# Decay on the exponentials and maxima six heads ahead, in a fused four-layer kernel

## The edit

The decay is split. For the 128 x 128 blocks on the diagonal, decay and mask ("near") are still added to the scores, now by three products of the BF16 identity with BF16 tables that sum to the table. Off the diagonal ("far"), the exponentials are multiplied in place by delta ** -0.25: GpSimd takes the 384 columns of the first chunk, VectorE the 256 and 128 of the others. The value products wait for these. In both softmax layers the maxima are taken six heads ahead instead of five, the masked queries seven instead of six, the tile of maxima has two buffers, and two of the query and key projections come one head earlier. The setup loads and splits the new tables.

```diff
+FAR_AT = [(128, 384), (640, 256), (1152, 128)]
...
-AHEAD = 5
-MASK_AHEAD = 6
+AHEAD = 6
+MASK_AHEAD = 7
...
-QK_AT = {8: 0, 12: 1, 15: 2}
+QK_AT = {7: 0, 11: 1, 15: 2}
...
-        neg_max = sb("neg_max", [P, NB, 112], F32)
+        neg_max = sb("neg_max", [P, 2, NB, 112], F32)
...
@@ GpSimd
+            def far(k, h):
+                at, n = FAR_AT[0]
+                pool.wait_ge(s["probs"].sem, s["probs"].now(k, 3 * h + 1))
+                row = probs[:, h % RH, at:at + n]
+                pool.tensor_tensor(row, row, g["far"][:, 0:n], ALU.mult)\
+                    .then_inc(s["far0"].sem, 1)
...
                 for h in range(H):
+                    if power_law and b * H + h:
+                        far(b - (h == 0), (h - 1) % H)
                     hh = h + MASK_AHEAD
                     if b + hh // H < B:
                         masked(b + hh // H, hh % H)
...
                         if b + hh // H < B:
                             pool.wait_ge(s["qm"].sem, s["qm"].now(b, hh + 1))
+                        elif power_law:
+                            pool.wait_ge(s["far0"].sem, s["far0"].now(b, h))
...
+            if power_law:
+                far(B - 1, H - 1)
...
@@ VectorE
-                    dve.wait_ge(s["maxT"].sem, s["maxT"].now(k, h // 4))
+                    dve.wait_ge(s["maxT"].sem, s["maxT"].now(k, h // 4 - 1))
...
-                                                 ALU.min, neg_max[:, i, 96 + h:97 + h])\
+                                                 ALU.min, neg_max[:, h // 4 % 2, i, 96 + h:97 + h])\
...
+            def far(k, h, c):
+                at, n = FAR_AT[c]
+                dve.wait_ge(s["probs"].sem, s["probs"].now(k, 3 * h + c + 1))
+                row = probs[:, h % RH, at:at + n]
+                dve.tensor_tensor(row, row, g["far"][:, 0:n], ALU.mult)\
+                    .then_inc(s["far%d" % c].sem, 1)
...
                 for h in range(H):
                     hh = h + AHEAD
+                    if power_law and (cur if h else prev):
+                        for c in (1, 2):
+                            far(b - (h == 0), (h - 1) % H, c)
                     if cur if hh < H else nxt:
                         neg_maxima(b + hh // H, hh % H, hh // H)
...
@@ TensorE, scores
-                if not power_law:
-
-                    for c, at, n in ((0, 0, P), (1, 0, P), (2, P, 2 * P)):
-                        pe.wait_ge(s["probs"].sem, s["probs"].now(b, 3 * (h - 1) + c + 1))
-                        pe.matmul(bank[c][:, at:at + n], g["ident_bf"][:, :],
-                                  g["causal_k"][:, 0:n], start=True, stop=False,
-                                  skip_group_check=True)
+                for c, at, n in ((0, 0, P), (1, 0, P), (2, P, 2 * P)):
+                    pe.wait_ge(s["probs"].sem, s["probs"].now(b, 3 * (h - 1) + c + 1))
+                    for m, near in enumerate(g["near"] if power_law else (g["causal_k"],)):
+                        pe.matmul(bank[c][:, at:at + n], g["ident_bf"][:, :], near[:, 0:n],
+                                  start=m == 0, stop=False, skip_group_check=True)
                 for c, kb, lo, n in blocks:
...
-                if power_law:
-                    for c, kb, lo, n in blocks:
-
-                        at = 0 if kb == 3 else P
-                        pe.matmul(bank[c][:, lo:lo + n], g["ident_r"][:, :],
-                                  g["decay_hi"][:, at:at + n], start=False, stop=False,
-                                  skip_group_check=True)
-                        last = pe.matmul(bank[c][:, lo:lo + n], g["ident_r"][:, :],
-                                         g["decay_lo"][:, at:at + n], start=False, stop=True,
-                                         skip_group_check=True)
...
@@ TensorE, times_values
-                pe.wait_ge(s["probs"].sem, s["probs"].now(k, 3 * (4 * gr + 3) + c + 1))
+                if power_law and kb != 3:
+                    pe.wait_ge(s["far%d" % c].sem, s["far%d" % c].now(k, 4 * gr + 4))
+                else:
+                    pe.wait_ge(s["probs"].sem, s["probs"].now(k, 3 * (4 * gr + 3) + c + 1))
```

More of the change, by code:

```diff
@@ L323, in softmax_layer @@
         s = signals(sems, layer, qk_ps=8, qk_hi=8, qk_lo=8, qm=16, v_ps=1, v_f=1, vs=4,
-                    max_ps=48, neg_max=64, maxT=4, max_t=4, qm_max=16, s_ps=48, probs=48, pv=16,
+                    max_ps=48, neg_max=64, maxT=4, max_t=4, qm_max=16, s_ps=48, probs=48, far0=16, far1=16, far2=16, pv=16,
                     u_sb=4, uT_ps=4, den=4, o_tok=4, oT_ps=1, o_T=1, s_ps_out=1, s_tok=1, xnT_ps=1,
@@ L417, in _ @@
             fills = [(k4[96:P, :, :].bitcast(F32), 1.0), (qm[96:P, :, :].bitcast(F32), 0.0),
-                     (neg_max[:, :, :], 0.0), (scan[0][:, 0:16, :], 0.0), (scan[1][:, 0:16, :], 0.0),
+                     (neg_max[:, :, :, :], 0.0), (scan[0][:, 0:16, :], 0.0), (scan[1][:, 0:16, :], 0.0),
                      (vs[:, :, :, :, :], 0.0), (vs[:, :, :, :, HD:HD + 1], 1.0)]
@@ L1041, in transpose_max @@
                 for i in range(NB):
-                    last = pe.transpose(out[0:112, i * P:(i + 1) * P], neg_max[:, i, :],
+                    last = pe.transpose(out[0:112, i * P:(i + 1) * P], neg_max[:, gr % 2, i, :],
                                         g["ident"][:, :])
@@ L1058, in scores @@
                 for c, kb, lo, n in blocks:
-                    if power_law and kb != 2:
-                        pe.wait_ge(s["probs"].sem, s["probs"].now(b, 3 * (h - 1) + c + 1))
                     last = pe.matmul(bank[c][:, lo:lo + n], k4[:, gr, kb * P:(kb + 1) * P],
-                                     qm[:, h % QM, T - n:T], start=power_law and lo == 0,
-                                     stop=not power_law, skip_group_check=True)
-                    if not power_law and kb != 3:
+                                     qm[:, h % QM, T - n:T], start=False, stop=True,
@@ L1065, in scores @@
+                                     skip_group_check=True)
+                    if kb != 3:
                         last.then_inc(s["s_ps"].sem, 1)
-                if power_law:
-                    for c, kb, lo, n in blocks:
-                        at = 0 if kb == 3 else P
-                        pe.matmul(bank[c][:, lo:lo + n], g["ident_r"][:, :],
-                                  g["decay_hi"][:, at:at + n], start=False, stop=False,
-                                  skip_group_check=True)
-                        last = pe.matmul(bank[c][:, lo:lo + n], g["ident_r"][:, :],
-                                         g["decay_lo"][:, at:at + n], start=False, stop=True,
-                                         skip_group_check=True)
-                        if kb != 3:
-                            last.then_inc(s["s_ps"].sem, 1)
@@ L2085, in _, with decay_tables @@
                 linear_tensor_qkv(pe, s, m, b + 1, 0, bank)
-def decay_table():
+def decay_tables():
     k, q = np.arange(P)[:, None], np.arange(T)[None, :]
     delta = (q - k).astype(np.float64)
-    t = np.where(delta > 0, -0.25 * np.log(np.maximum(delta, 1.0)) * np.sqrt(HD), 0.0)
-    t = np.where(delta < 0, NEG, t)
-    return np.concatenate([np.zeros((P, P)), t], 1).astype(np.float32)
+    near = np.where(delta > 0, -0.25 * np.log(np.maximum(delta, 1.0)) * np.sqrt(HD), 0.0)
+    near = np.where(delta < 0, NEG, near)[:, 0:P]
+    far = np.maximum(delta, 1.0)[:, P:] ** -0.25
+    return np.concatenate([near, near], 1).astype(np.float32), far.astype(np.float32)
 def constants():
@@ L2120, in constants @@
         "l0_select": select.reshape(P, -1),
-        "c_decay": decay_table(),
+        "c_near": decay_tables()[0],
+        "c_far": decay_tables()[1],
         "c_tri": (p[:, None] <= p[None, :]).astype(np.float32),
@@ L2163, in load_constants @@
     g["y_rows"] = nc.dram_tensor("y_rows", (Y_ROWS + PADS, D), F32).ap()
-    g["decay_hi"] = sb("decay_hi", [P, P + T], F32R)
-    g["decay_lo"] = sb("decay_lo", [P, P + T], F32R)
+    g["far"] = sb("far", [P, T - P], F32)
+    g["near"] = [sb(f"near{n}", [P, 2 * P], BF16) for n in range(3)]
     with ExitStack() as tmp:
@@ L2168, in load_constants @@
         raw_tri = tmp.enter_context(nc.sbuf_tensor("raw_tri", [P, P], F32))
-        raw_dec = tmp.enter_context(nc.sbuf_tensor("raw_decay", [P, P + T], F32))
+        raw_dec = tmp.enter_context(nc.sbuf_tensor("raw_decay", [P, 2, 2 * P], F32))
         consts = nc.alloc_semaphore(name="consts")
@@ L2175, in load_constants @@
                  (raw[:, :], dram["c_causal_k"]), (g["head_mask"][:, :], dram["c_head_mask"]),
-                 (raw_dec[:, :], dram["c_decay"]), (raw_tri[:, :], dram["c_tri"]),
+                 (raw_dec[:, 0, :], dram["c_near"]), (g["far"][:, :], dram["c_far"]), (raw_tri[:, :], dram["c_tri"]),
                  (g["before"][:, :], dram["c_before"]), (tables[:, :], dram["c_tables"])]
@@ L2207, in _ @@
             dve.tensor_copy(g["causal_k"][:, :], raw[:, :])
```

(11 more changed lines are left out.)

## The program it belongs to

```python
def power_law_mask(n, decay_scale):            # decay_scale = 0.25
    delta = (i - j).astype(jnp.float32)
    decay = jnp.where(delta > 0, -decay_scale * jnp.log(jnp.maximum(delta, 1.0)), 0.0)
    return jnp.where(j > i, -jnp.inf, decay)
...
scores = jnp.einsum('bhnd,bhmd->bhnm', Q, K) / jnp.sqrt(jnp.float32(dk))
scores = scores + power_law_mask(N, DECAY_SCALE)[None, None]
attn = jax.nn.softmax(scores, axis=-1)
out = jnp.einsum('bhnm,bhmd->bhnd', attn, V)
```

## Where the time went without the edit

| what | value |
|---|---|
| time, median of 3 (lowest to highest) | 2608.64 us (2604.13 to 2610.21) |
| profiled execution: its own time, span of its trace | 2605.25 us, 2603.3 us |
| busy over the span: TensorE, VectorE, ScalarE, GpSimd | 2098.8, 1667.0, 1073.6, 1004.5 us |
| second softmax layer, 2250 to 2300 us: TensorE, VectorE, ScalarE, GpSimd busy | 44.10, 26.00, 22.30, 20.73 us |
| first softmax layer, 900 to 950 us: the same | 44.59, 33.76, 28.54, 27.95 us |
| granted TensorE clock: mean; in those two stretches | 0.906; 1.00 and 0.97 |

### One profiled run, no edit

How to read it: one execution, slowest core, us unless ns; L and a number is a source line. 1 busy time by engine, 2 the same in 40 slices (tenths; PEclk the granted TensorE clock), 3 DMA queues, 4 the chain that set the end, 5 groups by cost and what they waited for, 6 DMA issues and landing times. The chain is left out here.

```text
span 2603.3 us, 46545 instructions
## 1 busy us (share of the span) xinstructions
PE 2098.8 (81%) x12590; PEld 1609.6 (62%) x12591; DVE 1667.0 (64%) x4422; ACT 1073.6 (41%) x2211; POOL 1004.5 (39%) x1101
## 2 busy tenths in 40 slices
PE   3888878787688888889945777766898989898994
PEld 2565555554556656568944565645776666676994
DVE  5777777777776666764556777776555555554444
ACT  2333333333255555555532323221444444444663
POOL 2222323321345555453542334333434444342444
PEclk8998898889599999999976787875999999999997
DMA  7100000001000000002230000010000000000223
GB/s 254 67 0 0 0 0 0 0 0 45 35 10 10 11 9 10 10 11 68 75 99 14 0 0 0 0 53 35 8 11 7 10 7 10 7 10 21 65 71 124
DMA packets 43039, 76.06 MB, mean 29 GB/s; under 512 B 8950, under 2 KB 32374, under 8 KB 41974
## 3 DMA queue, kind: packets, MB, share of 16 engines
q1 hardware_dynamic: 29500, 52.97, 6.1%
q0 software_dynamic: 9216, 19.94, 2.3%
q10 hardware_dynamic: 4224, 2.10, 0.3%
HBM read 52.96 MB, written 35.00 MB: 34 GB/s over the span
## 5 line engine op out<-in xcount | busy, mean ns | idle before, releaser
L827 DVE CUSTOM_DVE_ANT_0 psum<-psum,causal_q 128x512 f32<-128x512 f32 (+3 forms) x1024 | 474.3, 522 | 301.7 <-PE psum L1033 275.8
L563 ACT ACTIVATE probs<-psum 128x384 f32<-128x384 f32 (+1 forms) x768 | 347.8, 526 | 241.0 <-PE psum L1073 158.9
L447 POOL TENSOR_SCALAR qm<-q,head_mask 16x512 fp32r<-16x512 f32 x256 | 175.3, 695 | 511.0 <-ACT q L542 275.2
L1033 PE MATMUL psum<-k,qm 96*128 96x256 f32 (+2 forms) x1024 | 235.1, 344 | 46.6 <-DVE neg_max L827 31.0
L494 POOL DMA_INDIRECT y_rows<-probs,to_row x160 | 154.5, 966 | 196.3 <-ACT probs L632 168.3
L1033 PEld LDWEIGHTS psum<-k,qm 96*128 96x128 f32 x1024 | 176.7, 194 | 84.2 <-issue 21.9
L1061 PE MATMUL psum<-qm,k 128*128 128x256 f32 (+2 forms) x1024 | 227.7, 344 | 0.0
L438 POOL TENSOR_SCALAR qm<-q,head_mask 96x512 fp32r<-96x512 f32 x256 | 178.7, 701 | 95.6 <-DVE q L795 81.6
L1061 PEld LDWEIGHTS psum<-qm,k 128*128 128x128 f32 x1024 | 174.4, 191 | 29.7 <-issue 15.4
L1090 PE MATMUL psum<-probs,vs 128*32 128x512 f32 (+3 forms) x2048 | 190.8, 446 | 0.0
L1523 ACT ACTIVATE silu<-psum 128x512 f32<-128x512 f32 x136 | 81.2, 597 | 224.4 <-PE psum L165 222.7
(11 more groups left out here) (264 smaller groups left out, 4886.0 us busy)
## 6 DMA issues: line engine op xcount, KB each, us to landing
xs<-sorted SPq DMA_DIRECT2D x84, 144.0 KB
probs<-y_rows SPq DMA_DIRECT2D x32, 256.0 KB, 4.2
wup<-l_wup SPq DMA_DIRECT2D x2, 2048.0 KB, 8.1
wdn<-l_wdn SPq DMA_DIRECT2D x2, 2048.0 KB, 8.0
y_rows<-probs,to_row POOLq DMA_INDIRECT x160, 2.2
stage<-l_wup SPq DMA_DIRECT2D x17, 128.0 KB, 2.3
x_res<-L_attn_x ACTq DMA_DIRECT2D x8, 256.0 KB, 7.2
sorted<-tok,place POOLq DMA_INDIRECT x128, 2.3
```

The costliest lines, as they stand in the source:

```text
L447: pool.tensor_scalar(qm[96:112, h % QM, :], q4[96:112, gr, :].bitcast(F32), g["head_mask"][96:112, h:h + 1], 1.0, ALU.mult, ALU.mult).then ...
L563: act.activation(probs[:, h % RH, at:at + n], bank[c][:, lo:lo + n], ACT.Exp, scale=float(HD) ** -0.5).then_inc(s["probs"].sem, 1)
L827: dve.tensor_tensor_reduce(src[:, lo:lo + n], src[:, lo:lo + n], g["causal_q"][:, T - n:T], -1.0, 3e38, ALU.add, ALU.min, neg_max[:, i, 96 ...
L1033: last = pe.matmul(out[:, lo:lo + n], qm[0:96, h % QM, i * P:(i + 1) * P], k4[0:96, gr, 0:n], start=lo == 0, stop=True, skip_group_check=True)
```

## Expected

The prediction took TensorE to set the pace of both softmax layers, with a ceiling of about 200 us saved. It expected 118 us from the second and 25 from the first, 143, cut to 125 for contention: 2484 us, between 2445 and 2530.

## On the chip

The kernel now needs 3.2% less time.

The changed kernel takes 2525.16 us (median of 4 runs, 2520.75 to 2530.41) beside 2609.43 us for the kernel before: a ratio of 0.9681, 95% interval 0.9657 to 0.9705. The time lies inside the forecast range, but the gain is 84 us where 125 were forecast.

What follows compares the result with a forecast made beforehand.

Steps and rivals of the forecast that it cites:

- Both layers run head after head and TensorE sets their pace: Both softmax layers, 128 heads each: TensorE is busy 44 of 50 us, VectorE 26 to 34.
- Nine near products cost 0.45 us: Second softmax layer: nine narrow BF16 products replace eight decay products of 1.29 us, saving 0.85 us a head, 109 in all.
- One head more of lead hides the transposes' wait: Both softmax layers: hides a 1.50 us wait in 32 groups, 48 us apiece; 25 us saved in the first.
- VectorE's far columns cost 0.5 us a head, 0.8 if disturbed; GpSimd's 0.88: Second layer, 384 far columns each: 1.26 ns a column on VectorE, more if GpSimd disturbs it; 2.28 ns on GpSimd.
- TensorE's pace falling to 3.3: Second layer, us a head: VectorE near 3.0 and GpSimd 2.75 come close behind; 3.6 expected, 118 us saved.
- a loop of both raises the second layer to 5 us a head: Strongest way to slower: GpSimd's far product waits behind transposed maxima, value products wait for it; 2650 us; slower 0.03.
- A little goes to contention, 18 us: Whole kernel: the saving of 143 us is lowered to 125 for contention.

## Afterwards

### Why the prediction was right in direction and too high in gain

The main cause of the measured 84 us is the longer lead: put alone into the kernel before, it took 2533.61 us beside 2604.39, 71 of the 84 us. TensorE's wait for VectorE's maxima ahead of the transposes, over both layers (us in total, times), fell by 73 us with the lead alone, about as much as the time did. Before, then with the lead alone, then in the changed kernel:

```profile
  DVE neg_max L827: 91.9, 64
  DVE neg_max L827: 18.9, 59
  DVE neg_max L842: 27.2, 60
```

The decay's move gave TensorE most of the free time that was forecast, but almost none of it reached the end: on top of the lead it brought 4 us in the second layer. GpSimd does the far product that the value products need behind two pairs of masked maxima in its fixed order, the value products wait for it (13.8 us in 400, at most 1.8 at a time), and TensorE's granted clock falls to 0.97 over these 400 us. Masking the second pair one head later, with all work kept, took 2484.69 us: 40 us less, at a clock of 1.00.

That the time lies inside the range of 2445 to 2530 us is partly luck. The decay, which was to bring the larger part, brought little, and the lead, put alone, brought more than was counted; the sum ends 5 us inside the slow end of a wide range.

Point by point:

- *Both layers run head after head and TensorE sets their pace.* Right for the kernel before: with the lead alone TensorE was busy 393 of 400 us of the second layer. In the changed kernel it stood for 0.37 of 4.09 us a head; where GpSimd's far products were left out, it was busy 384 of 400 us, at 3.62 us a head.
- *Nine near products cost 0.45 us, so 0.85 us a head is saved.* A little off: three in a row of the first layer took 0.14, but nine took 0.57. Against the 1.29 us of the decay products before, that leaves 0.72 us a head, 92 us.
- *One head more of lead hides the transposes' wait, at most 48 us a layer; 25 us of it net in the first.* Right in mechanism, too cautious in size: 34 us in the first layer of the changed kernel, 50 us in the second with the lead alone.
- *VectorE's far columns cost 0.5 us a head, 0.8 if disturbed; GpSimd's 0.88.* Low: 557 and 358 ns for 256 and 128 columns, together 0.92, on VectorE, and 1.01 on GpSimd; the 0.8 had no row behind it. Leaving VectorE's out saved 22 us of the second layer, or 16 with the better order.
- *With TensorE's pace falling to 3.3, VectorE and GpSimd come close behind, "I expect 3.6 in the second layer (118 us saved)".* This is the step that failed: it measured 4.09 us a head and 54 us. The forecast compared each engine's busy time a head and added a margin. GpSimd's 2.75 us (3.0 measured) would have fitted in 3.6, but its order did not: from the first masked pair to the end of the needed far product it worked 5.8 us without a gap (from 2067.60 us), and in 18 of 24 cases it began when ScalarE had copied the maxima that VectorE had taken and TensorE transposed. The order alone was worth 40 us of the missing 64; the better one gave 3.79 us a head. VectorE's products hold 16 of the 24 left.
- *GpSimd's far product stands behind its wait for the transposed maxima and the value products wait for it, "a loop of both raises the second layer to 5 us a head".* The mechanism named here as the way to a slower kernel was there, at a smaller size. With the old lead it does win: with the decay moved but the maxima five heads ahead, the kernel took 2639.10 us, 4.78 us a head in the second layer, slower than before.
- *A little goes to contention, 18 us.* Not shown as one sum. Outside the two layers about 8 us came back. Some 4 of them are TensorE's wait for VectorE's last far product at the end of the second layer, which VectorE does only behind the first steps of the next stage; the four kernels with VectorE's far products all have it (4.1 to 4.2 us), and neither of the two without. The 3 us ahead of the first layer are not explained.

The parts do not add. In the second layer the lead alone saves 50 us, the move alone loses 33, and both save 54. The move needs the lead, since it lengthens the chain from VectorE's maxima to the value products that the lead loosens.

What stays open: how VectorE's products cost their 16 to 22 us is shown in part only. TensorE's wait ahead of the transposes is 16.5 us in 400 with them and 7.9 without, both with the better order. Which part of the lead (the maxima, the masked queries or the earlier projections) brought its 71 us was not tried. And the first layer took 437 us with the lead alone and 427 in the changed kernel, with the same work, at granted clocks of 0.97 to 0.98 and 1.00; what lowered the clock was not tried.

### What to carry to other kernels

When work moves from a full engine to one with free time, check the receiving engine's order, not only its busy share: list what stands ahead of the new instruction, what that waits for, and who waits for the result. Put the instruction with the nearest deadline first; here that was worth 40 us with no work removed. And try two parts of a change apart: one of these was nearly the whole gain, the other a loss when alone.

### What the runs showed of the hardware

A short pause can cost TensorE twice. In the changed kernel the granted clock was 0.87 of full speed in the 5 us that hold a wait of 1.81 us and 0.79 in the next 5, partly the 1.2 GHz level; nine weight loads took 1.20 us instead of 0.56. Of the 40 us that the better order gave back, half was busy time, and the clock over 400 us rose from 0.97 to 1.00. Not every such pause does it: with the decay moved and the old lead, a wait of 1.81 us that ended at 2033.05 us left the clock at 1.00 in its own 5 us and in the three stretches behind it.

VectorE's far products and GpSimd's instructions, which work on SBUF at the same time, slow each other. Between 1850 and 2250 us VectorE's far product of 256 columns took 457 ns on average with GpSimd's far products left out and 557 ns with them; the longest of all its far products took 872 and 2501 ns. GpSimd's masked query took 814 ns beside VectorE's far products and 719 ns without. The Trainium skill, "SBUF — State Buffer", section "SBUF: two separate sides", says that a VectorE instruction with two SBUF inputs and a GpSimd instruction that reads SBUF exclude each other for a whole instruction. The trace agrees in one long case: a far product of 2.48 us from 2078.30 us lasted through the rest of one GpSimd instruction and two more behind it, and ended 0.28 us after the last of them. That the lock is the cause was not isolated here.

GpSimd's two-input product cost 1.01 us for 384 columns, 2.62 ns a column, where another line's 1152 columns (2632 ns, rounding the result to FP32R) gave 2.28. The price by the column from the long instruction was 13% too low for this shorter one.
